# A transformer layer on eight cores: input stage with gate tiles of two groups as filler and a Pool power, output weight loads put off, eight weight maxima taken in the last input chunk

### What does this kernel compute?

```python
def attention_layer(x):                      # x: 2048 x 1024, after a plain LN
    x = ln(x, ln1_w, ln1_b)
    qk = silu(x @ Wqk.T + bqk)               # 256 wide
    v = silu(x @ Wv.T + bv)                  # 2048 wide
    qq, lq, qkk, lk = rope(qk * gamma[i] + beta[i])   # four heads
    attn = relu(qq @ qkk.T / 64 + bias) ** 2          # in groups of 64 tokens
    lin_kv = lk.T @ v / 2048
    gate = silu(x @ Wg.T + bg)               # 2048 wide
    return ln((gate * (attn @ v + lq @ lin_kv)) @ Wo.T + bo, ln2_w, ln2_b)
x = x + ln(attention_layer(ln(x)))
# FFN: weights fake-quantised by the largest absolute value of each matrix,
# plus a LoRA branch of rank 16
h = gelu(ln(x) @ q(Wfc).T + bfc + 2 * (ln(x) @ Afc.T) @ Bfc.T)
x = x + ln(h @ q(Wproj).T + bproj + 2 * (h @ Aproj.T) @ Bproj.T)
```

### Which lines change?

- The first chunk: statistics and normalisation in halves (tiles 0 and 1, then 2 and 3), its transposes tile by tile into eight PSUM banks, and the evictions shared between ACT (even) and DVE (odd).
- Pool computes each reciprocal root as one power with exponent -0.5 instead of three Newton steps on a guess from DVE; it also takes one step of the angle tables. The tables' first steps go ahead of the first statistics.
- No gate products in the first chunk. The second chunk has group 0 of chunk 0 as filler, the third and fourth have group 0 of chunk k-1 and group 1 of chunk k-2; three gate chunks stay behind the stage's last chunk. Gate eviction counts follow the new order. The second chunk's transposes use four banks.
- WQK is loaded after the third x tile, and the two halves of WOX later.
- DVE takes eight of the 64 weight maxima between the rotations of the last chunk, and four fewer after each of the first two groups.

The diff without declarations of semaphores and small buffers:

```diff
+
+GATE_ORDER = [(g, k, e)
+              for g, k in ((0, 0), (0, 1), (1, 0), (0, 2), (1, 1), (0, 3),
+                           (1, 2), (1, 3), (2, 0), (2, 1), (2, 2), (2, 3),
+                           (3, 0), (3, 1), (3, 2), (3, 3))
+              for e in range(4)]
+GATE_AT = {it: n for n, it in enumerate(GATE_ORDER)}
+
+
+def gates_beside(k):
+
+    if k == 0:
+        return []
+    return [(0, k - 1, e) for e in range(4)] + \
+        ([(1, k - 2, e) for e in range(4)] if k > 1 else [])
+
+
+def y_count(k, c):
+
+
+    return c // 2 + 1 if k == 0 else 8 * k - 4 + c + 1
...
-            k_pv = Count()
-
-            def rsqrt(k):
-
-                o = (k % 2) * 4
-                y = RY0[:, o:o + 4]
-                r = RT[:, o:o + 4]
-                g.wait_ge(guess_s, k + 1)
-                for it in range(3):
-                    if it:
-                        g.wait_ge(pv, k_pv.n)
-                    g.tensor_tensor(out=r, in0=y, in1=y, op=OP.mult
-                                    ).then_inc(pv, k_pv.up())
-                    g.wait_ge(pv, k_pv.n)
-                    g.tensor_tensor(out=r, in0=r, in1=VR[:, o:o + 4],
-                                    op=OP.mult).then_inc(pv, k_pv.up())
-                    g.wait_ge(pv, k_pv.n)
-                    g.tensor_scalar(out=r, in0=r, scalar1=-0.5, scalar2=1.5,
-                                    op0=OP.mult, op1=OP.add
-                                    ).then_inc(pv, k_pv.up())
-                    g.wait_ge(pv, k_pv.n)
-                    if it < 2:
-                        g.tensor_tensor(out=y, in0=y, in1=r, op=OP.mult
-                                        ).then_inc(pv, k_pv.up())
-                    else:
-                        g.tensor_tensor(out=RV[:, o:o + 4], in0=y, in1=r,
-                                        op=OP.mult).then_inc(rs_s, 1)
+            def rstd(n, lo, hi):
+
+                g.wait_ge(xvar_s, n + 1)
+                g.tensor_tensor(out=RV[:, lo:hi], in0=VR[:, lo:hi],
+                                in1=NHALF[:, 0:hi - lo], op=OP.pow
+                                ).then_inc(rs_s, 1)
 
             g.iota(PIDX[:, :], [[1, 1]], channel_multiplier=1,
                    allow_small_or_imprecise_dtypes=True).then_inc(idx_s, 1)
-            g.dma_start(out=WQK[:, :], in_=wqk_h).then_inc(wqk_s, 16)
+            g.iota(RND, [[512, 4], [1, 512]], channel_multiplier=0,
+                   allow_small_or_imprecise_dtypes=True).then_inc(idx_s, 1)
             g.memset(HPI[:, :], PI_LO / 2).then_inc(ms_s, 1)
             g.memset(EPSC[:, :], EPS).then_inc(ms_s, 1)
+            g.memset(NHALF[:, :], -0.5).then_inc(ms_s, 1)
             for r in range(4):
                 g.dma_start(out=BRW[32 * r:32 * r + 1, :],
                             in_=bv_h[r // 2:r // 2 + 1, :]
                             ).then_inc(brw_s, 16)
-            g.iota(RND, [[512, 4], [1, 512]], channel_multiplier=0,
-                   allow_small_or_imprecise_dtypes=True).then_inc(idx_s, 1)
+            g.wait_ge(ang_s, 2)
+            g.tensor_tensor(out=TURN, in0=TURN, in1=RND, op=OP.subtract
+                            ).then_inc(turn_s, 1)
+            g.wait_ge(ms_s, 3)
+            rstd(0, 0, 2)
+            g.wait_ge(stg_s[2], 16)
+            g.dma_start(out=WQK[:, :], in_=wqk_h).then_inc(wqk_s, 16)
+            g.dma_start(out=WA[:, :], in_=wv_h[0]).then_inc(wv_s[0], 16)
+            rstd(1, 2, 4)
             g.memset(ATT[:, :], 0.0).then_inc(ms_s, 1)
-            g.wait_ge(stg_s[2], 16)
-            g.dma_start(out=WA[:, :], in_=wv_h[0]).then_inc(wv_s[0], 16)
-            rsqrt(0)
             g.wait_ge(stg_s[2], 32)
             g.dma_start(out=WB[:, :], in_=wg_h[0]).then_inc(wg_s[0], 16)
-            rsqrt(1)
-            rsqrt(2)
+            rstd(2, 4, 8)
+            rstd(3, 0, 4)
             g.dma_start(out=WC[:, :], in_=wg_h[1]).then_inc(wg_s[1], 16)
-            rsqrt(3)
+            rstd(4, 4, 8)
             g.dma_start(out=LN2W[:, :], in_=ln2w_h).then_inc(ln2_s, 16)
             g.dma_start(out=LN2B[:, :], in_=ln2b_h).then_inc(ln2_s, 16)
             g.dma_start(out=AFC[:, :], in_=afc_h).then_inc(lor_s, 16)
             g.dma_start(out=BFCT[:, :], in_=bfct_h).then_inc(lor_s, 16)
             g.wait_ge(vmm_s, 16)
             g.dma_start(out=WA[:, :], in_=wv_h[1]).then_inc(wv_s[1], 16)
-            g.wait_ge(gmm_s, 16)
+            g.wait_ge(gmm_s, GATE_AT[0, 3, 3] + 1)
             g.dma_start(out=WB[:, :], in_=wg_h[2]).then_inc(wg_s[2], 16)
-            g.wait_ge(att_s, 4)
-            g.dma_start(out=WOX[:, 0:4096], in_=wo_h[0]).then_inc(wo_s, 16)
-            g.dma_start(out=WOX[:, 4096:8192], in_=wo_h[1]).then_inc(wo_s, 16)
             g.wait_ge(gmm_s, 32)
             g.dma_start(out=WC[:, :], in_=wv_h[2]).then_inc(wv_s[2], 16)
             g.wait_ge(vmm_s, 32)
             g.dma_start(out=WA[:, :], in_=wg_h[3]).then_inc(wg_s[3], 16)
             g.dma_start(out=BRW[0:1, :], in_=bo_h).then_inc(bo_s, 16)
             g.dma_start(out=BRW[32:33, :], in_=bo_h).then_inc(bo_s, 16)
+            g.wait_ge(att_s, 4)
+            g.wait_ge(rope_s, 16)
+            g.wait_ge(gmm_s, 40)
+            g.dma_start(out=WOX[:, 0:4096], in_=wo_h[0]).then_inc(wo_s, 16)
             g.wait_ge(gmm_s, 48)
             g.dma_start(out=WB[:, :], in_=wv_h[3]).then_inc(wv_s[3], 16)
+            g.wait_ge(pamm_s, 24)
+            g.dma_start(out=WOX[:, 4096:8192], in_=wo_h[1]).then_inc(wo_s, 16)
             g.wait_ge(vmm_s, 48)
             g.dma_start(out=WC[:, :], in_=wo_h[2]).then_inc(wo_s, 16)
             g.wait_ge(gmm_s, 64)
...
@@ -532,9 +540,9 @@
                 w = (WB, WC, WB, WA)[gr]
                 if k == 0 and e == 0:
                     pe.wait_ge(wg_s[gr], 16)
-                ng = 16 * gr + 4 * k + e
-                if gr == 0 and e < 2:
-                    pe.wait_ge(qkev_s, 2 * k + e + 1)
+                ng = GATE_AT[gr, k, e]
+                if ng in (0, 1, 4, 5, 12, 13):
+                    pe.wait_ge(qkev_s, {0: 4, 4: 6, 12: 8}[ng - e] - 1 + e)
                 else:
                     pe.wait_ge(gev_s, ng - 1)
                 for c in range(ND):
...
+            def y_transpose0():
+
+                for tt in range(4):
+                    pe.wait_ge(zdone_s, tt + 1)
+                    for c in range(ND):
+                        m = pe.matmul(bank(c)[:, tt * 128:(tt + 1) * 128],
+                                      zx_at(tt)[:, c * 128:(c + 1) * 128],
+                                      IDENT, start=True, stop=True)
+                        if tt == 3:
+                            m.then_inc(yTmm_s, 1)
+
             def y_transpose(k, c):
-                if c >= 2:
-                    pe.wait_ge(yev_s, 8 * k + c - 1)
+                b = 4 + c % 4 if k == 1 else 6 + c % 2
+                if c == 0:
+                    pe.wait_ge(zdone_s, 4 * k + 4)
+                if k == 1:
+                    if c < 2:
+                        pe.wait_ge(qkev_s, c + 1)
+                    elif c >= 4:
+                        pe.wait_ge(yev_s, y_count(1, c - 4))
+                elif c >= 2:
+                    pe.wait_ge(yev_s, y_count(k, c - 2))
                 elif c == 0:
-                    pe.wait_ge(zdone_s, 4 * k + 4)
-                    if k >= 2:
-                        pe.wait_ge(att_s, k - 1)
-                elif k >= 2:
+                    pe.wait_ge(att_s, k - 1)
+                else:
                     pe.wait_ge(lkev_s, 2 * k - 2)
-                if k == 1 and c < 2:
-                    pe.wait_ge(yev_s, 7 + c)
                 for tt in range(4):
                     m = pe.matmul(
-                        bank(6 + c % 2)[:, tt * 128:(tt + 1) * 128],
+                        bank(b)[:, tt * 128:(tt + 1) * 128],
                         zx_at(4 * k + tt)[:, c * 128:(c + 1) * 128],
                         IDENT, start=True, stop=True)
                 m.then_inc(yTmm_s, 1)
 
             def qk_chunk(k):
-                pe.wait_ge(yev_s, 8 * k + 8)
+                pe.wait_ge(yev_s, y_count(k, 7))
                 if k == 0:
+                    pe.wait_ge(yd_s, 4)
                     pe.wait_ge(wqk_s, 16)
                 for qc in range(2):
-                    if k:
-                        pe.wait_ge(gev_s, 4 * (k - 1) + 3 + qc)
+                    if k >= 2:
+                        pe.wait_ge(gev_s, (3, 11)[k - 2] + qc)
                     for c in range(ND):
                         m = pe.matmul(bank(4 + qc),
                                       WQK[:, c * 256 + qc * 128:
@@ -622,9 +646,7 @@
                     m.then_inc(qkmm_s, 1)
 
             pe.wait_ge(ld_s, 32)
-            pe.wait_ge(ms_s, 3)
-            for c in range(ND):
-                y_transpose(0, c)
+            y_transpose0()
             for k in range(4):
                 if k:
                     lk_transpose(k - 1)
@@ -634,15 +656,19 @@
                 else:
                     pe.wait_ge(brw_s, 64)
```

(175 more changed lines are left out.)

### Where does the old version spend its time?

How to read it: one execution, slowest core, us unless ns; L and a number is a source line. 1 busy time by engine, 2 the same in 40 slices (tenths; PEclk the granted TensorE clock), 3 DMA queues, 4 the chain that set the end, 5 groups by cost and what they waited for, 6 DMA issues and landing times.

```text
span 1043.4 us, 13846 instructions; the slowest of 8 cores (1041.0 to 1043.4 us)
## 1 busy us (share of the span) xinstructions
PE 963.9 (92%) x4992; PEld 430.9 (41%) x4992; DVE 507.5 (49%) x878; ACT 347.8 (33%) x455; POOL 65.5 (6%) x146
## 2 busy tenths in 40 slices
PE   0888799999999998999989999999999999999993
PEld 0433344444444444444444444444444444444441
DVE  3766542652552547788877656714124333112221
ACT  0866543133123220467686332202113233211110
POOL 3110200000000000011110000001000000000000
PEclk9998899999999999999999999999999999999997
DMA  6515549467367346534338877932213444001110
GB/s 149 153 48 122 124 81 203 161 182 221 122 184 213 128 82 88 120 63 79 62 72 246 263 235 214 283 110 81 72 61 129 126 139 121 1 31 59 34 60 40
DMA packets 36371, 129.44 MB, mean 124 GB/s; under 512 B 4688, under 2 KB 5328, under 8 KB 34768
## 3 DMA queue, kind: packets, MB, share of 16 engines
q1 hardware_dynamic: 25920, 92.42, 28.4%
q0 software_dynamic: 10096, 36.00, 17.0%
q10 hardware_dynamic: 288, 0.14, 0.1%
HBM read 134.64 MB, written 12.58 MB: 141 GB/s over the span
## 4 chain that ended last, share of the span: by engine, by line
PE 75%; DVE 14%; ACT 4%; issue 4%; DMA 1%; POOL 1%; DVEq 0%; SPq 0%; POOLq 0%; ACTq 0%
PE PP L726 21%; PE PP L693 20%; PE PP L524 10%; PE PP L541 9%; DVE ST L1052 3%; DVE ST L1054 3%; PE PP L558 3%; PE PP L577 2%; PE PP L761 2%; PE PP L703 2%; DVE U L1206 1%; DMA STG<-x 1%; ACT Y L868 1%; PE PP L617 1%; PE PP L584 1%
## 5 line engine op out<-in xcount | busy, mean ns | idle before, releaser
L693 PE MATMUL PP<-Y,WB 128*128 128x512 bf16 x1024 | 232.0, 380 | 1.2 <-ACT H L978 1.2
L726 PE MATMUL PP<-WPJ,H 128*128 128x512 bf16 x896 | 197.8, 379 | 0.0
L693 PEld LDWEIGHTS PP<-Y,WB 128*128 128x128 bf16 x1024 | 95.2, 98 | 120.6 <-issue 14.6
L726 PEld LDWEIGHTS PP<-WPJ,H 128*128 128x128 bf16 x896 | 87.4, 98 | 106.3 <-issue 1.3
L978 ACT ACTIVATE H<-PP,COLS,QS 128x1024 bf16<-128x1024 f32 x64 | 77.0, 1205 | 150.8 <-PE PP L703 150.7
L1235 DVE TENSOR_SCALAR STG<-STG,QS 128x1024 f32<-128x1024 f32 x96 | 72.1, 751 | 97.7 <-PE PP L703 80.7
L1189 DVE TENSOR_REDUCE MXP<-STG 128x1 f32<-128x1024 f32 x64 | 75.2, 1213 | 45.9 <-DMA STG<-wfc 27.7
L1052 DVE BATCH_NORM_STATS2 ST<-PP 128x6 f32<-128x512 f32 x32 | 22.1, 689 | 151.6 <-PE PP L734 146.2
L1206 DVE TENSOR_TENSOR U<-PP,U 128x512 bf16<-128x512 f32 x64 | 43.2, 692 | 88.9 <-PE PP L584 88.5
L853 ACT ACTIVATE V<-PP 128x512 bf16<-128x512 f32 x64 | 37.8, 595 | 114.6 <-PE PP L524 114.4
L862 ACT ACTIVATE U<-PP,COLS 128x512 bf16<-128x512 f32 x64 | 43.9, 687 | 66.4 <-PE PP L541 66.3
(11 more groups left out here) (153 smaller groups left out, 1042.9 us busy)
## 6 DMA issues: line engine op xcount, KB each, us to landing
STG<-wfc SPq DMA_DIRECT2D x96, 512.0 KB, 5.1
STG<-wpj SPq DMA_DIRECT2D x64, 512.0 KB, 5.2
STG<-x SPq DMA_DIRECT2D x16, 512.0 KB, 8.0
out<-OUT POOLq DMA_DIRECT2D x16, 512.0 KB, 3.0
XB<-x POOLq DMA_DIRECT2D x16, 256.0 KB, 4.5
scr_x<-XB POOLq DMA_DIRECT2D x16, 256.0 KB, 4.6
X2T<-scr_x POOLq DMA_DIRECT2D x16, 256.0 KB, 3.8
WA<-wv POOLq DMA_DIRECT2D x2, 1024.0 KB, 8.5
```

The lines of the kernel that those rows point to most:

```text
L693: pe.matmul(ps[:, nh * 512:(nh + 1) * 512], WF[:, (o1 % 4) * 1024 + c * 128: (o1 % 4) * 1024 + (c + 1) * 128], y_at(h, c, nh * 512, 512), ...
L726: pe.matmul(ps[:, nh * 512:(nh + 1) * 512], H[:, f * 1024 + i * 128: f * 1024 + (i + 1) * 128], wpj_at(f)[:, nh * 512:(nh + 1) * 512], sta ...
```

### How long did it take before?

| | |
|---|---|
| median of 3 runs | 1045.56 us (1044.98 to 1046.81) |
| profiled execution, its own time | 1044.89 us |
| its span (slowest core) | 1043.4 us (cores 1041.0 to 1043.4) |
| PE busy over the span | 963.9 us (92%) |
| DVE / ACT / POOL busy | 507.5 / 347.8 / 65.5 us |
| PE share of the chain that ended last | 75% (DVE 14%, ACT 4%, issue 4%) |
| PE busy, 0 to 20 / 20 to 30 / 30 to 40 us | 0.00 / 2.75 / 8.35 us |
| granted clock, 60 to 70 / 70 to 80 / 80 to 90 us | 0.83 / 1.00 / 0.83 |

### What did the forecast say?

The prediction took TensorE as not full in the input stage and setting the pace behind it: 24 + 110 + 9 + 6 + 5 = 154 us instead of 173.4, 19 us less, so 1026.5 us, range 1016 to 1038 us.

### Did it help?

Change in run time: -1.6%.

The changed kernel takes 0.9842 of the time of before (95% interval 0.9818 to 0.9865): 1029.43 and 1029.82 us in two runs, against 1044.98 to 1047.38 us in the four runs of before of that session (median 1046.2 us; 18 runs of it in a later session have the median 1045.6 us, which stands below for before). Two other runs of the changed kernel had the cores of one die at a lower clock (1108.0 and 1119.4 us); runs of that kind, which the kernel before has as well, are left out here and in all that follows.

The account below looks back on a forecast made before the run.

Parts of the forecast that it names:

- TensorE sets the pace behind the stage: Behind the input stage: TensorE sets the pace, so the 19 us gained should last to the end.
- The start: First chunk: last norm ends near 20 us, eight evictions on two engines take about 3 us, qk begins near 24 us.
- the power: At the start: one power replaces 4.0 us of Pool steps (18.98 to 22.99 us).
- The new hole: After the first chunk, which no gates fill: TensorE idle for about 9 us, from 35 to 44 us.
- Waits and clock: Input stage behind the hole, where gate items cover the evictions: 6 us left for waits, 5 us for half clock.
- The other side: First 35 us: shared DMA lands WQK or WA 10 us late, hole 20 us, clock falls, about 1048 us; slower 0.04.
- The base of the difference: Input stage, up to the first V-by-LKT products: 154 us instead of 173.4 us, 19 us less.
- the put-off loads: Behind the input stage: the moved weight loads have slack, so the gain should last; no size given.
- The early maxima: Last chunk of the input stage: the eight early maxima, about 10 us of DVE, fit in.

### Why was the prediction right?

The prediction was 1026.5 us with a range of 1016 to 1038 us, and the kernel took 1029.6 us against 1045.6 us. The direction, the place (the input stage) and the end of the stage within 2 us held. The terms of the sum did not all hold; two of them erred in opposite directions. What the parts are worth, and why moving the loads is harmless, the prediction had wrong or only half right.

**The main cause.** The input stage ends 16.2 us earlier (mean of the eight cores 155.1 us against 171.3 us), and the rest of the kernel is as long as it was (874.5 and 874.3 us). TensorE sets the pace behind the stage, so what is gained in it lasts to the end, as predicted. On the profiled core the gain in the stage is an earlier first transpose (13.7 us instead of 26.2 us) and 6.6 us less busy time of TensorE for the same products, of which fewer run at half rate; its waits in between are 22.1 us, no fewer than before (20.5 us). Two things had to come together: a reciprocal root that Pool computes in one operation, on a DVE order that has little other work while it waits for it, and gate products that cover the evictions. With the old root put back into the changed kernel all is lost (1045.7 us). With the old order of gates and no early maxima it loses 7.3 us (1036.9 us).

**The start.** The prediction had the qk products begin near 24 us, by halves of the normalisation, the power, and evictions on two engines. They began at 24.02 us, as the last normalisation ended at 20.0 us and the evictions took 3.0 us; before they began at 33.4 us. With the power alone in the old kernel they began at 29.05 us. What the halves, the eight banks and the shared evictions give each of the other 5 us was not tried. (The prediction speaks of three tiles' statistics ahead of the old start; it was four.)

**The new hole.** With no gates in the first chunk, TensorE was to idle some 9 us, from 35 to 44 us. It idled 6.6 us, from 37.0 to 43.6 us.

**Waits and clock.** Six us were put down for waits behind the hole and 5 us for half clock. The waits were 9.0 us (1.7 for normalised tiles, 5.7 and 1.1 for evictions, 0.5 for the transposed keys LKT). Behind the start three stretches ran at half rate: 5.20 and 5.30 us for sixteen qk products instead of 3.6 us, together 3.3 us, and 4.20 us for the 32 transposes right behind the hole, about 2 us too long, so some 5.5 us in all. The hole was thus over-estimated by 2.4 us and the waits under-estimated by 3.0 us. That these cancel is luck: the stage was to end at 154 us and ended at 155.8 us on the profiled core.

**The other side.** The prediction's way to a loss was that first weights land late, the hole grows to 20 us and the clock falls behind it. On the profiled core TensorE waited for no weight in the first 250 us. The clock did fall behind the hole (granted 0.50 from 43.5 to 47 us), but only for the 2 us just named.

**The base of the difference.** The predicted 19 us were 173.4 less 154. But 173.4 us was the slowest core's stage end; the mean was 171.3 us, with cores from 169.5 to 173.4. Reading the stage from one core made the gain 2 us too large, which with the 1 us by which the mean came late (155.1 us) is the whole error of 3 us.

**What was mis-sized: the power.** The prediction took it as the saving of a 4.0 us chain in the start. In the old kernel it alone gave 6 us (1039.7 us): DVE waited 4.3 us for the first root and 0.5 to 1.3 us for each of the other three, because a rotation (the products that rotate a head) lay between the statistics and the normalisation. In the changed kernel it is worth 16 us. There the first chunk has two roots, in the second the rotation still lies in between but DVE no longer stands 2.4 us for ScalarE ahead of it, and from the third chunk on no rotation does: with the old root back, the five sets of transposes came 3.8, 7.6, 11.0, 13.9 and 17.0 us later, and DVE waited 15.5 us for roots (2.7 to 4.6 us for each) instead of 1.0 us. The traces show the waits and that the delays add up; that DVE's order makes them longer follows from where they lie, since no run put back DVE's order alone. The effects of the parts are therefore not a sum: the power is worth 6 us without the other parts, and the other parts without the power are worth nothing (1045.7 us against 1045.6 us).

**What was right for a weaker reason: the put-off loads.** The prediction said that the moved weight loads have slack, which is true of where they went. It did not see that where they came from was no longer free. Left in their old place, the two loads of WOX (output weights) run while the tiles of wfc (FFN weights) come for DVE's maxima: a tile then takes 21.3 us to land instead of 7.6, DVE waits 10.5 and 7.1 us for two of them ahead of the first attention outputs, and TensorE waits 4.5 us for DVE. That costs 5 us (1034.85 us in a single run, and 1034.7 us with the maxima put back too). In the kernel before, the same loads cost nothing, since they were issued 18 us ahead of the end of the stage and not 11 us. The Trainium skill, "DMA: Bandwidth & Descriptors", section "Queues, rings and completion order", says that each DMA engine takes turns between its queues packet by packet. The trace agrees so far as two more loads on Pool's queue, beside the two that run there in either case, slow those on the sync engine's queue nearly threefold.

**The early maxima.** "About 10 us of DVE fit into the last chunk" holds with the new order of gates, which puts twelve gate items between the last chunk's V products and the scores: the stage ends at 155.1 us without them and at 155.0 us with them. With the old order they cost 8.9 us (1045.8 against 1036.9 us): TensorE waited up to 9.2 us for LKT behind a maximum whose tile had not landed. That they gain anything was not shown: with the WOX loads in the old place the kernel took 1034.7 us without and 1034.85 us with them; the case with the loads put off was not tried.

### What carries over to other kernels?

A short chain of small dependent operations costs what the engine behind it has no other work for. Move that engine's work so that it needs the result at once, and the chain's price is paid at every turn (2.7 to 4.6 us five times here, where before only the first wait of 4.3 us was above 1.3 us). When a stage is shortened, look at the transfers that used to fall into it or right behind it: they now meet others, and an order that had slack may need to be moved as part of the same change. Split a gain into start, waits and busy time before you explain it: here the waits that the change aimed at only moved. Take the length of a stage as the mean over the cores before it goes into a sum, but look at the single cores too, and expect parts that work on one chain not to add up.

### What did the runs show of the hardware?

A small Pool operation that takes 0.20 us by itself took 0.59 and 0.46 us while DVE ran a rotation's products. Both are in the timeline of the changed kernel with the old root:

```profile
46.21 0.69 DVE L1184 TENSOR_TENSOR TAB<-UB,TAB 128x1024 bf16<-128x1024 bf16 x1
46.36 0.59 POOL L401 TENSOR_TENSOR RT<-RY 128x4 f32<-128x4 f32 x1 [9.56 <-DVE RY L1134]
46.82 0.68 DVE L1186 TENSOR_TENSOR TAB<-UB,TAB 128x1024 bf16<-128x1024 bf16 x1
47.10 0.46 POOL L404 TENSOR_TENSOR RT<-RT,VR 128x4 f32<-128x4 f32 x1
...
48.92 0.20 POOL L404 TENSOR_TENSOR RT<-RT,VR 128x4 f32<-128x4 f32 x1
```

The power of the changed kernel shows it too: on four elements it took 1.44 us in the second chunk, beside a rotation, and 1.01 and 1.03 us in the two chunks after it, where no rotation ran (0.72 us on two elements). And it goes both ways: a DVE operation on 128x2 elements took 1.46 us instead of 0.17 us while Pool subtracted 128x2048 elements (4.51 us):

```profile
6.85 4.51 POOL L403 TENSOR_TENSOR ANG<-ANG 128x2048 f32<-128x2048 f32 x1
...
8.84 0.68 DVE L1077 BATCH_NORM_STATS2 ST<-STG 128x6 f32<-128x512 f32 x1
9.62 0.21 DVE L1080 BATCH_NORM_AGGREGATE MV<-ST 128x2 f32<-128x12 f32 x1
9.94 1.46 DVE L1101 TENSOR_SCALAR VR<-MV 128x2 f32<-128x2 f32 x1
```

It ended when Pool did (11.40 and 11.36 us). So it was on other cores, whenever it began: from 9.36 us it took 2.03 us, from 9.86 us 1.54 us, and from 11.38 us, when Pool was done, 0.17 us. DVE's statistics in the same stretch kept their 0.68 us. The small operation was held up, then, until Pool's was over, and not slowed.

The Trainium skill, "GPSIMD Engine Reference", section "1. Specifications", says that Pool's access to SBUF, the memory of the engines, is shared with VectorE, with contention for VectorE's instructions in a two-port mode or with two SBUF inputs. The rotation's products have two SBUF inputs, so the trace agrees; whether the operation at 9.94 us, which has one, ran in a two-port mode the trace does not show.
